# A two-layer graph network on one core: the feature product and the attention's plan are placed ahead of and between the chunks of the sort, and the relation rows come from two matmuls

### Which function is being tuned?

```python
h = relu(layernorm(x))
feat = (h @ W).reshape(N, 2, 64)                      # layer 0
e = leaky_relu(el[src] + er[dst], 0.2)
alpha = softmax of e over the edges of one dst
x = x + gamma * layernorm(segment_sum(feat[src] * alpha, dst) + bias) + beta

agg = entity = relu(layernorm(x)); out = 0            # layer 1, head = src, tail = dst
rel = edge_emb[edge_type]                             # 64 relations x 128
for _ in range(3):
    h, t = agg[head], agg[tail]
    att = sum((h @ q_w) * tanh((rel * t) @ k_w), axis=1)
    w = softmax of att over the edges of one head
    agg = normalize(segment_sum(w * rel * t, head) / max(count, 1))
    out = out + agg + entity
x = x + out
```

### What does the change do?

Inputs: `w`, the attention vectors and `x` are loaded ahead of the edges; the rest of the inputs has a semaphore of its own, `late_in`. The memsets ahead of the loads cover only the padding. The norm uses `bn_stats` in two halves, and it and the feature product stand ahead of the sort. The packing of the edges is cut into pieces between the first chunks, and the attention's plan into pieces between chunks 72 and 112. After the sort only the hops' plan is made. The attention may start when its own list is decoded and stored. In all passes the peers of a unit are loaded four steps earlier on a semaphore of their own, and GpSimd waits for that one. The types are broadcast to 128 partitions, and the relation rows take two matmuls for each half group.

```diff
-            sp.dma_start(xs[:, 0:NB - 1, :], x...)            # behind the edges
+            for lo, hi in HALVES:                             # ahead of the edges
+                sp.dma_start(xs[:, lo:to, :], x[lo * P:to * P, :]...).then_inc(inputs_in, 16)
...
+            sp.wait_ge(feat_whole, 1)
+            sp.dma_start(feat_d..., feat).then_inc(feat_stored, 16)
+            sp.dma_start(er_d..., er[:]).then_inc(feat_stored, 16)
             sp.wait_ge(packed_ready, 1)
...
-            sp.wait_ge(sorted_stored, 3 * 16)
+            sp.wait_ge(sorted_stored, 16)
             sp.wait_ge(pipes_free, 1)
...
                 def step(b, k):
+                    j = k - k % R + R
+                    if not b.last and k % R == PEERS_AT:      # PEERS_AT = 3
+                        if not (b.first and j < U):
+                            sp.wait_ge(q["gathered"][(j - R - 1) % R], b.landed("gathered", j - R - 1))
+                        sp.dma_start(peer_r[:, j % U:j % U + R, :]..., at).then_inc(q["peers"][j // R % 2], 16)
...
-                        sp.dma_start(flat(peer_r), at(peers[layer], 2)).then_inc(d, 16)
                         sp.dma_start(flat(key_r), row(key_d[layer]).partition_broadcast(P)).then_inc(d, 16)
...
-                            sp.dma_start(flat(type_r)[0:RELS], row(type_d).partition_broadcast(RELS)).then_inc(d, 16)
+                            sp.dma_start(flat(type_r), row(type_d).partition_broadcast(P)).then_inc(d, 16)
...
# GpSimd
-            pool.wait_ge(tails_stored, 16)
             for s in range(2):
+                pool.wait_ge(windows_in[s], 16)
                 if s == 0:
-                    pool.wait_ge(windows_in, 32)
                     pool.wait_ge(feat_stored, 32)
                 else:
                     pool.wait_ge(decoded, 1)
+                    pool.wait_ge(tails_stored, 16)
...
-                    pool.wait_ge(q["unit"][k // R], b.landed("unit", k))
+                    pool.wait_ge(q["peers"][k // R], b.landed("peers", k))
...
# TensorE: the feature product stands ahead of this loop
             for n in range(CHUNKS + 1):
...
+                if n == TOTALS_AT:                            # 68
+                    mm(bank[7][:, 0:NB], ones[:], counts[:]).then_inc(totals_ready, 1)
+                if n in TABLES_AT:                            # 84, 88, 92, 96
+                    table_rows(bank[7], *tables()[i], 0).then_inc(blocks_ready, 1)
...
                     for c in range(2):
-                        for i in range(3):
-                            last = mm(bank[0][:, c * P:(c + 1) * P], hot_r[0:RELS, j % R, c * P:(c + 1) * P], emb3[:, i, :], i == 0, i == 2)
+                        mm(bank[0][:, c * P:(c + 1) * P], hot_r[:, j % R, c * P:(c + 1) * P], emb_pair[:], True, False)
+                        last = mm(bank[0][:, c * P:(c + 1) * P], hot_r[0:RELS, j % R, c * P:(c + 1) * P], emb_low[:], False, True)
...
# ScalarE: one Sign pass in each chunk from chunk 12, before in every second from chunk 0
-                if n % 2 == 0 and n // 2 < NB:
-                    b = n // 2
+                b = n - SIGNS_AT
+                if 0 <= b < NB:
...
# VectorE
+            variance(*HALVES[0], xs)
+            scales(0, *HALVES[0])
+            variance(*HALVES[1], xs)
+            scales(1, *HALVES[1])
...
             for n in range(CHUNKS):
+                pack(n)                # n = 2, 4, 6, 8, 10, 11, 14
+                plan_target(n)         # n = 72, 77, 82, 86, 90, 94, 98, 101, 104, 108, 112
...
-            for s in range(2):
-                make_plan(s)
-            norm(xs[:], agg[:], 1)
-            do(V.tensor_scalar(agg[:], agg[:], 0.0, None, ALU.max))
+            plan_windows(1)            # ... to plan_targets(1)
...
                 if layer == 1:
-                    V.tensor_scalar(hot_r[0:RELS, j % R, :], type_r[0:RELS, j % U, :], rowid[0:RELS, 0:1], None, ALU.is_equal)
+                    V.tensor_scalar(hot_r[:, j % R, :], type_r[:, j % U, :], rel_row[:, 0:1], None, ALU.is_equal)
```

More of the change, by code:

```diff
@@ L54 @@
 PART_WORDS = 13 * F
+HALVES = ((0, 24), (24, NB))
+HALF_AT, ROOT_AT = (0, 8), (0, 3)
+BATCH = 3 * F
+BATCHES = 13
+SIGNS_AT, TOTALS_AT = 12, 68
+TABLES_AT = (84, 88, 92, 96)
 SW = F + 2
@@ L176, in gnn_kernel @@
         window_of = [sb(f"window_of{s}", [LANES, R], I32) for s in range(2)]
-        peers = [sb(f"peers{s}", [P, TILES], I32) for s in range(2)]
+        peers = [sb(f"peers{s}", [P, TILES + 2 * R], I32) for s in range(2)]
         lastg = [sb(f"lastg{s}", [P, NB], I32) for s in range(2)]
@@ L312, in gnn_kernel @@
         meta_ready = sem("meta_ready")
-        meta_stored = sem("meta_stored")
+        meta_stored = [sem(f"meta_stored{i}") for i in range(2)]
         scattered = [sem(f"scattered{i}") for i in range(2)]
@@ L325, in gnn_kernel @@
         order_known = sem("order_known")
-        windows_stored = sem("windows_stored")
-        windows_in = sem("windows_in")
+        windows_stored = [sem(f"windows_stored{i}") for i in range(2)]
+        windows_in = [sem(f"windows_in{i}") for i in range(2)]
         var_ready = sem("var_ready")
@@ L353, in gnn_kernel @@
         pipes_free = sem("pipes_free")
+        peers_loaded = [sem(f"peers_loaded{i}") for i in range(2)]
+        block_loaded = [sem(f"block_loaded{i}") for i in range(U)]
         pipes = []
@@ L357, in gnn_kernel @@
                 "unit": [sem(f"{q}unit_loaded{i}") for i in range(2)],
-                "block": [sem(f"{q}block_loaded{i}") for i in range(U)],
+                "peers": peers_loaded,
+                "block": block_loaded,
                 "gathered": [sem(f"{q}gathered{i}") for i in range(R)],
@@ L408, in _ @@
+            sp.wait_ge(decoded, 1)
+            sp.dma_start(key_d[0].rearrange("(l w) -> l w", l=LANES), s_key).then_inc(sorted_stored, 16)
+            for i in range(2):
+                sp.wait_ge(meta_stored[i], 16)
+            sp.wait_ge(sorted_stored, 16)
             sp.wait_ge(pipes_free, 1)
@@ L733, in gather_runs, with tables, table_rows @@
                 last.then_inc(run_summed, 1)
+            def tables():
+                return [(table, h) for table in (rowid[0:NB, :], offset_rows[:]) for h in range(2)]
+            def table_rows(to, table, h, s):
+                return mm(to[:, 0:NG // 2], table, member_of[s][0:NB, h * (NG // 2):(h + 1) * (NG // 2)])
             pe.wait_ge(consts_made, 1)
[L736 to L760, removed]
             pe.wait_ge(weights_ready, 1)
@@ L776, in _ @@
                     last.then_inc(feat_ready, 1)
+            for n in range(CHUNKS + 1):
+                if n < CHUNKS:
+                    if n == 0:
+                        pe.wait_ge(feat_copied, FB)
+                    rank(n)
+                if n >= 1:
+                    gather_runs(n - 1)
+                if n == TOTALS_AT:
+                    pe.wait_ge(signs_done, NB)
+                    mm(bank[7][:, 0:NB], ones[:], counts[:]).then_inc(totals_ready, 1)
+                if n in TABLES_AT:
+                    i = TABLES_AT.index(n)
+                    if i == 0:
+                        pe.wait_ge(member_ready, 1)
+                    else:
+                        pe.wait_ge(table_copied, i)
+                    table_rows(bank[7], *tables()[i], 0).then_inc(blocks_ready, 1)
+            pe.wait_ge(order_counted, 1)
+            mm(bank[3][:, 0:1], ones[:], few[:, 9:10]).then_inc(order_summed, 1)
+            pe.wait_ge(counts_ready, 1)
+            mm(bank[1][:, 0:NB], ones[0:NB, :], diag[:]).then_inc(totals_ready, 1)
+            pe.wait_ge(member_ready, 2)
+            for i in range(4):
+                table_rows(bank[3 + i], *tables()[i], 1).then_inc(blocks_ready, 1)
             for s in range(2):
@@ L893, in _ @@
         def _(act):
[L895 to L900, removed]
+            for t in range(FB + 1):
+                if t in ROOT_AT:
+                    lo, hi = HALVES[ROOT_AT.index(t)]
+                    act.wait_ge(var_ready, ROOT_AT.index(t) + 1)
+                    nc.scalar.activation(rows[6][:, lo:hi], rows[5][:, lo:hi], ACT.Sqrt).then_inc(std_ready, 1)
+                if t in HALF_AT:
+                    act.wait_ge(scale_ready, HALF_AT.index(t) + 1)
+                if t < FB:
+                    if t >= BATCHES:
+                        act.wait_ge(hiddenT_ready, t - BATCHES + 1)
+                    for i in range(min(3, NB - 3 * t)):
+                        b = 3 * t + i
+                        last = nc.scalar.activation(hidden[t % BATCHES][:, i * P:(i + 1) * P], xs[:, b, :], ACT.Relu,
+                                                    scale=rows[7][:, b:b + 1], bias=stat[2][:, b, 0:1])
+                    last.then_inc(hidden_ready, 1)
+                if t >= 1:
+                    act.wait_ge(hiddenT_ready, t)
+                    if t >= 3:
+                        act.wait_ge(feat_ready, t - 2)
+                    n = min(3, NB - 3 * (t - 1)) * P
```

(107 more changed lines are left out.)

390 lines of the change are left out of this document (179 added, 211 removed).

### Where does the old version spend its time?

The page is one execution under the profiler, slowest core; times in us unless marked ns, Lnnn a source line. Parts: engine busy times, 40 slices in busy tenths (PEclk is TensorE's granted clock), DMA queues, the critical chain, the costliest instruction groups (busy, mean ns, idle before and its releaser), DMA issues.

```text
span 9962.7 us, 287067 instructions
## 1 busy us (share of the span) xinstructions
PE 8791.4 (88%) x70817; PEld 7215.1 (72%) x70817; DVE 7908.6 (79%) x33588; ACT 7284.3 (73%) x23542; POOL 6843.0 (69%) x7059
## 2 busy tenths in 40 slices
PE   7992777788885999999997999999997999999997
PEld 7981666667674777777775777777775777777775
DVE  8884999999998777777776777777776777777776
ACT  1210999999997777777775777777775777777776
POOL 2331777777775777777775777777775777777775
PEclk9995999999998999999998999999998999999999
DMA  1002444444443555555556555555556555555556
GB/s 35 5 4 49 108 109 108 110 107 108 109 107 96 145 145 146 146 146 145 144 146 127 145 146 146 146 145 145 144 146 125 146 145 146 147 145 145 144 146 118
DMA packets 1110164, 1224.41 MB, mean 123 GB/s; under 512 B 452596, under 2 KB 847626, under 8 KB 1109740
## 3 DMA queue, kind: packets, MB, share of 16 engines
q1 hardware_dynamic: 863264, 752.80, 26.2%
q0 software_dynamic: 229008, 460.45, 21.3%
q10 hardware_dynamic: 17724, 9.01, 0.6%
HBM read 957.40 MB, written 260.45 MB: 122 GB/s over the span
## 4 chain that ended last, share of the span: by engine, by line
PE 43%; DMA 16%; issue 15%; DVE 10%; POOL 10%; ACT 4%; SPq 1%; DVEq 1%; POOLq 0%; ACTq 0%
PE bank L702 35%; DMA agg<-agg_d,arena 13%; POOL agg L670 9%; PE bank L855 3%; PE bank L840 3%; PE bank L808 2%; ACT arena L958 2%; DVE agg L1412 2%; DVE agg L1402 2%; DMA agg<-feat_d,arena 1%; DVE arena L1538 1%; ACT arena L1037 1%; DVE arena L1392 1%; DMA arena<-type_d 1%; DVE arena L1515 1%
## 5 line engine op out<-in xcount | busy, mean ns | idle before, releaser
L670 POOL DMA_INDIRECT agg<-agg_d,arena x5124 | 4862.8, 949 | 1752.4 <-issue 1520.6
L1538 DVE TENSOR_TENSOR arena<-agg,bank 128x256 f32<-128x256 f32 x2562 | 1077.9, 421 | 1547.9 <-DMA agg<-agg_d,arena 806.4
L670 POOL DMA_INDIRECT agg<-feat_d,arena x1708 | 1624.2, 951 | 565.1 <-issue 459.9
L702 PE MATMUL bank<-arena 128*128 128x129 f32 x10248 | 1822.4, 300 | 121.1 <-ACT arena L1037 109.0
L702 PEld LDWEIGHTS bank<-arena 128*128 128x128 f32 x10248 | 1341.1, 190 | 407.5 <-issue 155.8
L702 PE MATMUL bank<-tmp,wide 128*128 128x256 f32 x5124 | 1542.6, 383 | 0.5 <-DMA wide<-left_d 0.5
L1033 ACT ACTIVATE arena<-arena 128x1 f32<-128x1 f32 x2562 | 755.1, 295 | 1073.8 <-DVE arena L1376 1027.1
L702 PE MATMUL bank<-tmp,kw_s 128*128 128x256 f32 x5124 | 1536.6, 382 | 0.0
L1028 ACT ACTIVATE arena<-agg,arena 128x256 f32<-128x256 f32 x2562 | 1339.8, 523 | 15.1 <-DVE arena L1531 15.1
L702 PE MATMUL bank<-emb,arena 64*128 64x128 bf16 x15372 | 1302.1, 219 | 1.8 <-ACT wide L949 1.8
L1041 ACT ACTIVATE tmp<-bank 128x256 f32<-128x256 f32 x2562 | 985.6, 385 | 375.2 <-PE bank L702 299.5
(11 more groups left out here) (234 smaller groups left out, 15947.4 us busy)
## 6 DMA issues: line engine op xcount, KB each, us to landing
state_d<-arena SPq DMA_DIRECT2D x488, 455.0 KB
arena<-key_d SPq DMA_DIRECT2D x489, 448.0 KB
wide<-left_d SPq DMA_DIRECT2D x2562, 64.0 KB
arena<-type_d SPq DMA_DIRECT2D x367, 224.0 KB
agg<-agg_d,arena POOLq DMA_INDIRECT x5124
agg<-feat_d,arena POOLq DMA_INDIRECT x1708
arena<-er_d SPq DMA_DIRECT2D x854, 1.0 KB
arena<-peers SPq DMA_DIRECT2D x489, 7.0 KB
```

The costliest lines, as they stand in the source:

```text
L670: nc.gpsimd.indirect_dma_start(out=rows_r[:, k % R, c, 0:width], out_offset=None, in_=table, in_offset=bass.IndirectOffsetOnAxis(ap=peer_r ...
L702: return nc.tensor.matmul(out, lhsT, rhs, start=start, stop=stop)
L1538: V.tensor_tensor(val_r[:, j % R, :, 0:F], rows_r[:, j % R, :, 0:F], bank[0][:, 0:G].rearrange("p (c f) -> p c f", c=2), ALU.mult).then_in ...
```

### How fast was the old version?

| | us |
|---|---|
| median of three runs | 9967.88 |
| the profiled execution's own time | 9964.54 |
| its span in the profile | 9962.7 |
| TensorE busy | 8791.4 (88%) |
| TensorE weight loads busy | 7215.1 (72%) |
| VectorE busy | 7908.6 (79%) |
| ScalarE busy | 7284.3 (73%) |
| GpSimd busy | 6843.0 (69%) |
| bytes moved by DMA | 1224.41 MB, 123 GB/s |

### What did the forecast say?

GpSimd's gathers were taken to bound the passes, with TensorE second. Gains of 153 us ahead of the attention and 15 in the hops, less 8 and 15 around the sort, made 145 us: 9823 us, range 9765 to 9870.

### What happened to the run time?

Change in run time: -1.6%.

| | before | after |
|---|---|---|
| median of the runs, us | 9965.74 (4 runs, 9961.36 to 9969.3) | 9810.26 (4 runs, 9803.61 to 9813.96) |
| the profiled execution's own time, us | 9964.54 | 9807.02 |
| its span, us | 9962.7 | 9805.2 |
| ratio of the runs | | 0.9843, 95% interval 0.9826 to 0.9861 |

The kernel became 155.5 us (1.6%) faster. The forecast was 9823 us, range 9765 to 9870.

A forecast was written before the change was run, and what follows sets the result against it.

The forecast's parts named there:

- What bounds the passes: Four passes, 8.5 ms: GpSimd sets the pace, two gathers of 1.25 us a group, 2.50 us; TensorE, 96% busy, is second limit.
- Taking two of six small matmuls makes room on TensorE: Each hop group: two of six small matmuls fewer gives TensorE room but hardly moves the hops; no separate size.
- the strongest way to end slower: Passes: type broadcast doubles to 448 KB a unit; 1 us GpSimd stall in 366 units gives 10190 us; slower: chance 0.03.
- The hops: Three hops: 5 us less each, from peers arriving earlier where a pass begins and ends and a shorter drain; 15 us.
- From the sort to the attention: Last sort store to attention at its pace: about 85 us instead of 238, so 153 us less.
- The start of the sort: Ahead of the sort: it begins about 8 us later, for norm and product less shorter memsets and packing.
- The term for the norm and product: Ahead of the sort: norm and product delay its start, net of shorter memsets and packing, by about 8 us.
- The sort itself: In the sort: some 30 us of VectorE pieces mostly fit, table matmuls cost TensorE 6 us; together 15 us more.
- the gain behind the sort: Between sort and attention: plan, norm, product, stores and setups leave the path or shrink; 153 us less.
- the cost ahead of and in the sort: Before and during the sort: about 8 us of later start and 15 us of added work.

### Why the prediction came out near, and where its steps missed

The kernel became 155.5 us faster, and the main cause is work that left the path between the sort and the attention. From the last store of the sort to the first gather of the attention 237.0 us lay before and 52.5 us lie after, 184.5 us less; 39.8 us of that are paid back earlier, by a sort that starts 17.5 us later and takes 22.3 us longer. With the four passes put back as they were and only the front changed, the kernel took 9833.1 us against 9974.2 us of the kernel before on the same chip: ratio 0.9853, where the whole change has 0.9843. By the chains of waits in the two traces, what left this path is the attention's plan (24 us), the norm and feature product (58), the store of feat and er (32.3) and the store of the types (19.0). The forecast of 9823 us was 13 us too high, and that it came so near is in part luck: its misses cancel.

**What bounds the passes.** The prediction said that GpSimd, with two gathers of 1.25 us for each group, sets their pace and TensorE is the second limit. That held, in two steps. With one gather in fourteen left out of the hops the changed kernel took 9695.7 us, only 115 us less, because TensorE needs 2.48 us for a group. With TensorE's small matmuls made cheaper as well it took 9350.5 us, against 9812.3 us with the cheaper matmuls and all gathers: 462 us less for 366 gathers. And TensorE's relief by itself, from 2.48 to 2.03 us a group, left the time where it was (ratio 0.9852 against 0.9843). The page's own chain of the changed kernel, followed back from its end, lies on TensorE for 63% of the span. With two engines at 2.48 and 2.50 us such a chain does not tell which of them sets the pace; the runs do.

**"Taking two of six small matmuls makes room on TensorE."** This step was wrong. TensorE's busy share of a hop rose from 96% to 99% and its group from 2.38 to 2.48 us. Six matmuls of 64 rows took 0.44 us, 0.07 each; four that alternate between 128 and 64 rows take 0.63 us, 0.16 each. With zeros added, so that all four use 128 rows, they take 0.23 us, 0.06 each. All other matmuls of a group use 128 rows. So the four that alternate make four steps between 128 and 64 rows where they and their neighbours meet, and the 0.40 us by which 0.63 exceeds 0.23 are 0.10 us a step. The six of 64 rows make two steps, one before them (they start 0.31 us after the matmuls ahead of them, against 0.21 in the changed kernel) and one behind. Two matmuls less, at 0.06 us, and two steps more, at 0.10, give the 0.1 us by which the group grew. The Trainium skill, "TensorEngine Tiling (Array Packing)", section Key Properties, says that a change of tiling mode, not merely of tile, drains TensorE. If weights of 64 rows among weights of 128 count as such a change, which no run here tests by itself, the traces agree with it: about 0.1 us for each step. The prediction counted matmuls, not what they alternate with. That it cost no time is luck: GpSimd's 2.50 us still lie just above 2.48. The two-matmul form alone, on the kernel before, gave 9968.1 against 9974.2 us, ratio 0.9993 (0.9983 to 1.0002). It holds the doubled broadcast of the types too, which the prediction named as the strongest way to end slower: no such stall came.

**The hops.** Forecast 15 us less, measured 15.8 us less from the first hop gather to the end in these two traces. Part of it is the peers' own semaphore: with the peers back on the unit's semaphore GpSimd waits 6.2 us for the types at the second unit of the first hop, and at that hop's end 24.3 us in one place before, where 16.6 and 3.3 us remain. But four traces with the changed passes (the changed kernel, the plan behind the sort, the store in pieces, all matmuls on 128 rows) spread from 6711 to 6724 us in this stretch, and the two with the passes as before (the kernel before and the changed front alone) have 6727 and 6732. So the size is known only as 3 to 20 us, and that 15 was met is not shown.

**From the sort to the attention.** I forecast 85 us until the attention runs at its pace, it is 52.5. The prediction gave no parts for its 85 us, so the term was mis-sized as a whole. The trace shows two pieces of work on VectorE that do not hold the attention back. The hops' plan, the only one left there, lies from 781 to 807 us beside the readback of the first list. The hops' own list is decoded only at 844 us, 12 us behind the first attention gather, but GpSimd runs ahead into its ring of seven groups. It then stalls for 5.2 and 1.2 us, and the pass from first to last gather takes 2144.6 us, where it took 2144.8. What leads the stretch now is GpSimd's own sequence: order check and tail store (10 us), seven readback gathers (15.5), 11.1 us in which it waits for their landing and for VectorE's decoding of 5.6 us, seven gathers (13.5), and 2.2 us for the peers. With the attention's plan put back behind the sort the first attention gather came 21.1 us later and the kernel took 9841.5 us, ratio 0.986.

**The start of the sort.** I forecast 8 us later, it is 17.5. The term for the norm and product was mis-sized, and the wait that it left out is one for VectorE. The product begins at 32 us, but TensorE then waits 10.1 us, until 48.7, for VectorE to copy its first results. Meanwhile VectorE unpacks the edges (from 37.6 to 45.7 us) and makes the first masks, which its program puts ahead of those copies, and ScalarE waits 10.0 us for TensorE. Only behind that, from about 53 us on, does ScalarE pace the product, with three ReLUs (1.06 us) and a copy (0.47 us) for each batch, 1.52 us a batch, to 67 us. These are rows of the changed kernel's timeline and, the last two, of its chain of waits:

```profile
48.43 0.15 DVE L1402 TENSOR_SCALAR er<-bank 128x6 f32<-128x6 f32 x1
48.73 1.68 PE L737 MATMUL bank<-wx,tmp 128*128 128x134 f32 x6 [10.07 <-DVE er L1402]
51.08 0.48 ACT L957 COPY tmp<-bank 128x384 f32<-128x384 f32 x1 [9.98 <-PE bank L784]
...
59.12 0.47 ACT tmp L957
59.59 1.06 ACT tmp L949 x3
```

No run put the copies ahead of the unpacking, so what of the 10 us that order would give back is not shown.

**The sort itself.** I forecast 15 us more, it is 22.3. The pieces of the plan, tables included, cost 7.3 us (with them behind the sort, its last store came 7.3 us earlier), well under the 15 of the forecast. The term that was missing is the store of feat and er. The prediction let it leave the path at no cost, but it now runs under the sort's first chunks. The 49 KB of er landed 33 us after their issue, a chunk's indirect store landed only 19.0 us after its issue, and TensorE stood still for 12.8 us, with the clock granted at 0.52 of full, near the lower of its two levels (1.2 GHz), from 90 to 100 us and at 0.80 in the next 10 us. With the store in seven pieces the last store of the sort came 9.0 us earlier and the kernel took 9813.3 us, ratio 0.9831, whose interval overlaps the changed kernel's. About 6 us of the 22.3 belong to neither. The trace puts them into the first chunks: from the first store of the sort to the thirteenth 82.7 us pass where 64.0 passed, 18.7 more, and the stall is 12.8 of these. The pieces of the packing stand there, but no run took them out.

The Trainium skill, "DMA: Bandwidth & Descriptors", section Specifications, gives 512 B as the least transfer for full rate. The er store has two floats, 8 bytes, to a row, and the trace agrees: from 70 to 84 us, with feat's rows of 528 B, the DMA moved 237 GB/s on average, and from 84 to 100 us, with nearly all packets under 512 B, it moved 5 GB/s.

In sum: the gain behind the sort was set 32 us too small, the cost ahead of and in the sort 17 us too small, and the passes nearly right as a sum; 13 us remain on the median.

### What carries over to other kernels?

Find the engine that issues at a fixed pace with no waits, count its instructions for the stage, and take no gain from any other engine there; to prove it, take away the second limit first and then some of the pacer's work, since a test on one alone can be cut short by the other. When matmuls are merged to save some, keep all of them on the same number of rows as their neighbours, with zeros where need be, and count the steps between row numbers: here four that alternated between 128 and 64 rows took longer than six of 64 in one row. A store moved under a busy stage can stop that stage, and the one here had rows of a few bytes; sent in pieces it did so no more. Longer rows are the other way, which no run here tried. And when work is moved ahead of a stage, look at the order within each engine: here the product waited 10 us for VectorE, which had other work ahead of the copies.

### What did the runs show of the hardware?

- Alternating matmuls of 128 and 64 rows of bf16, 128 columns each, start 0.16 us apart; the same four on 128 rows start 0.06 us apart, six of 64 rows in a row 0.07 us apart on average, with the step back to 128 rows in it. In the alternating case the weight load of the 64-row matmul starts with the matmul, 0.16 us of idle time on the load side before it, where otherwise it runs ahead.

```profile
4103.01 0.09 PEld L737 LDWEIGHTS bank<-emb_low,arena 64*128 64x128 bf16 x1 [0.16 <-issue]
```

- With TensorE at 2.03 us in a group of 2.50 its mean granted clock over the kernel was 0.959, against 0.979 in the changed kernel, where it was busy 99% of a hop. The time was the same.
- Indirect gathers of 128 rows were started 1.25 us apart wherever GpSimd did not wait, 0.94 us of work and 0.30 us of issue: in the attention (1200 to 2700 us) at a DMA share of 0.41 to 0.43 and 108 to 109 GB/s, and in the hops (3500 to 5000 us) of all runs at 0.52 to 0.57 and 145 to 167 GB/s.
